# Token slots of a mixture of experts without padding between experts, added up in SBUF accumulators

## The edit

The sorted items now fill tiles of 128 without padding: 2T tiles (`FULL`, 16 and 8). A tile that holds a border between experts is computed once for each expert in it; such a pair of tile and expert is a piece, and there are again S = 2T + 7 of them, each with routing weight 0 on the rows that are not its own. So gather, gate and up, transposes and down run 23 and 15 times as before. The weighted result of a piece is added by VectorE into an accumulator of its tile in SBUF (`y_acc`), whose number VectorE loads into a register. The one-hot rounds run once a tile, 16 and 8 times, at a lag of 10 steps instead of 3, since a tile may get pieces for 7 steps more; the loop has 16 + 10 and 8 + 10 steps, 23 + 3 and 15 + 3 before. ScalarE takes over the copy of the transposed rows (`turned`) and the zeroing of the accumulators. The routing gets a second one-hot table (`in_tile`, for token numbers by tile) and more small operations for the numbers of pieces. A gather now waits for the Silu of an earlier piece, not for its `y_parts`. The accumulators lie over `xn` and `xnt`, which are dead by then.

```diff
-    CODES = S + S % 2
+    FULL = TOP * T
+    PIECES = S + S % 2
+    LAST_OF = E - 1
+    LATE = 2 * PIECES + FULL
+    ZEROED = FULL // TILES
...
-    XT_LEAD, HID_LAG, DOWN_LAG, SUM_LAG = 2, 1, 2, 3
+    XT_LEAD, HID_LAG, DOWN_LAG = 2, 1, 2
+    SPREAD_LAG, DONE_LAG, SUM_LAG = 1 + LAST_OF, DOWN_LAG + LAST_OF, 3 + LAST_OF
...
-    STEPS = range(-XT_LEAD, S + SUM_LAG)
+    STEPS = range(-XT_LEAD, FULL + SUM_LAG)
...
-        xnt = s.sb("xnt", [P, T * P])
+        xnt = c.both[:, TILES:TILES + T, :].rearrange("p t d -> p (t d)")
+        y_acc = c.both[:, 0:FULL, :]
...
-            for j in range(S):
-                if j + AHEAD < S:
-                    if j:
-                        pool.wait_ge(high_done, j)
-                    gather(j + AHEAD)
+            for j in range(S - AHEAD):
+                if j:
+                    pool.wait_ge(silu_done, j)
+                gather(j + AHEAD)
...
+            act.wait_ge(x_stored, 32)
+            act.wait_ge(xnt_ready, 2)
+            act.wait_ge(scores_ready, 2)
+            for lo in range(0, FULL, TILES):
+                tiles = y_acc[:, lo:lo + TILES].rearrange("p t d -> p (t d)")
+                nc.scalar.activation(tiles, c.ident[:, 0:1].broadcast_to([P, TILES * D]), ACT.Copy, scale=0.0).then_inc(acc_done, 1)
             for j in STEPS:
                 if 0 <= j < S:
                     act.wait_ge(both_ready, j + 1)
                     nc.scalar.activation(hid[j % HID_RING][:, 0:HID], p_gate[j % 2][:, 0:HID], ACT.Silu).then_inc(silu_done, 1)
-                x = j + XT_LEAD
-                if x < S:
+                hidden, x = turns(j)
+                if hidden or x:
+                    act.wait_ge(turn_ready, turned_at(j))
+                    at = slice(0 if hidden else HID_PAD, HID_PAD + P if x else HID_PAD)
+                    nc.scalar.activation(turned[j % 3][:, at], p_turn[:, at], ACT.Copy).then_inc(turn_copied, 1)
+                if x:
                     act.wait_ge(turn_copied, turned_at(j))
-                    nc.scalar.activation(x_parts[x % 3][:, 0, :], turned[j % 3][:, HID_PAD:], ACT.Copy).then_inc(x_high, 1)
-                done = j - DOWN_LAG
-                if 0 <= done < S:
-                    if done == 0:
-                        act.wait_ge(weight_at_ready, 1)
-                    act.wait_ge(y_ready, done + 1)
+                    nc.scalar.activation(x_parts[(j + XT_LEAD) % 3][:, 0, :], turned[j % 3][:, HID_PAD:], ACT.Copy).then_inc(x_high, 1)
+                done = j - DONE_LAG
+                if 0 <= done < FULL:
+                    act.wait_ge(acc_done, ZEROED + done + LAST_OF + 1)
                     if done >= SUM_RING:
                         act.wait_ge(summed, done - SUM_RING + 1)
-                    nc.scalar.activation(y_parts[done % SUM_RING][:, 0, :], p_y, ACT.Copy,
-                                         scale=weight_at[:, done:done + 1]).then_inc(high_done, 1)
-            act.wait_ge(summed, S)
+                    nc.scalar.activation(y_parts[done % SUM_RING][:, 0, :], y_acc[:, done, :], ACT.Copy).then_inc(high_done, 1)
+            act.wait_ge(summed, FULL)
...
-            then(nc.vector.tensor_tensor(in_slot[:], c.pack_r["slot_code"][:, 0:CODES].unsqueeze(1).broadcast_to([P, ITEMS, CODES]),
-                                         items.unsqueeze(2).broadcast_to([P, ITEMS, CODES]), ALU.is_equal))
-            own.did(nc.vector.tensor_tensor(
-                slot_value[:], in_slot[:], rows.rearrange("p t k -> p (t k)").unsqueeze(2).broadcast_to([P, ITEMS, CODES]), ALU.mult))
+            then(nc.vector.scalar_tensor_tensor(out=piece_code[:], in0=best_atf[:], scalar=float(P), in1=code[:], op0=ALU.mult, op1=ALU.add))
+            row_codes = rows.rearrange("p t k -> p (t k)").unsqueeze(2)
+            then(nc.vector.tensor_tensor(in_piece[:], c.pack_r["slot_code"][:, 0:PIECES].unsqueeze(1).broadcast_to([P, ITEMS, PIECES]),
+                                         piece_code[:].rearrange("p t k -> p (t k)").unsqueeze(2).broadcast_to([P, ITEMS, PIECES]),
+                                         ALU.is_equal))
+            own.did(nc.vector.tensor_tensor(piece_value[:], in_piece[:], row_codes.broadcast_to([P, ITEMS, PIECES]), ALU.mult))
...
-                nc.vector.tensor_tensor(slot_weight[:, :, n, :], in_slot[:],
-                                        weight_parts[:, n, :].bitcast(F32).unsqueeze(2).broadcast_to([P, ITEMS, CODES]),
+                nc.vector.tensor_tensor(late_values[:, :, n * PIECES:(n + 1) * PIECES], in_piece[:],
+                                        weight_parts[:, n, :].bitcast(F32).unsqueeze(2).broadcast_to([P, ITEMS, PIECES]),
                                         ALU.mult).then_inc(weights_ready, 1)
+            then(nc.vector.tensor_tensor(in_tile[:], c.pack_r["slot_code"][:, 0:FULL].unsqueeze(1).broadcast_to([P, ITEMS, FULL]),
+                                         items.unsqueeze(2).broadcast_to([P, ITEMS, FULL]), ALU.is_equal))
+            nc.vector.tensor_tensor(late_values[:, :, 2 * PIECES:], in_tile[:], row_codes.broadcast_to([P, ITEMS, FULL]), ALU.mult).then_inc(weights_ready, 1)
...
-            nc.vector.tensor_copy(x_index[:], p_table[:, 0:CODES]).then_inc(index_ready, 1)
-            then(nc.vector.tensor_tensor(ended[:], bases[0:1, 1:E].unsqueeze(1).broadcast_to([1, S, E - 1]),
-                                         c.pack_r["slot_at"][0:1, 0:S].unsqueeze(2).broadcast_to([1, S, E - 1]), ALU.is_le))
-            then(nc.vector.tensor_reduce(experts_over[:], ended[:], axis=AX_X, op=ALU.add))
-            nc.vector.tensor_copy(expert[:], experts_over[:]).then_inc(expert_ready, 1)
-            own.did(nc.vector.tensor_copy(token_at[:], p_table[:, 0:CODES]))
+            nc.vector.tensor_copy(x_index[:], p_table[:, 0:PIECES]).then_inc(index_ready, 1)
+            then(nc.vector.tensor_scalar(starts[:], bases[0:1, 1:E], -(P - 1) / 2.0, ROUND, ALU.add, ALU.add))
+            then(nc.vector.scalar_tensor_tensor(out=first_piece[:], in0=starts[:], scalar=ROUND + P * (FULL - 1), in1=c.pack_r["slot_at"][0:1, 1:E],
+                                                op0=ALU.min, op1=ALU.add))
+            then(nc.vector.tensor_tensor(begun[:], first_piece[:].unsqueeze(1).broadcast_to([1, S, E - 1]),
+                                         c.pack_r["slot_code"][0:1, 0:S].unsqueeze(2).broadcast_to([1, S, E - 1]), ALU.is_le))
+            then(nc.vector.tensor_reduce(whose[:, 0, :], begun[:], axis=AX_X, op=ALU.add))
+            then(nc.vector.scalar_tensor_tensor(out=whose[:, 1, :], in0=c.pack_r["slot_at"][0:1, 0:S], scalar=1.0 / P, in1=whose[:, 0, :],
+                                                op0=ALU.mult, op1=ALU.subtract))
+            nc.vector.tensor_copy(piece[:], whose[:]).then_inc(piece_ready, 1)
             dve.wait_ge(weight_table_ready, 1)
-            then(nc.vector.tensor_copy(weight_at[:], p_weight[:, 0:CODES]))
-            nc.vector.tensor_tensor(weight_at[:], weight_at[:], p_weight[:, CODES:2 * CODES], ALU.add).then_inc(weight_at_ready, 1)
+            own.did(nc.vector.tensor_copy(token_at[:], p_weight[:, 2 * PIECES:LATE]))
+            then(nc.vector.tensor_copy(weight_at[:], p_weight[:, 0:PIECES]))
+            nc.vector.tensor_tensor(weight_at[:], weight_at[:], p_weight[:, PIECES:2 * PIECES], ALU.add).then_inc(weight_at_ready, 1)
             dve.wait_ge(weight_at_ready, 1)
             if first:
                 split_weights(3)
             for j in STEPS:
-                nxt = j - 1
-                if 0 <= nxt < S:
+                nxt = j - SPREAD_LAG
+                if 0 <= nxt < FULL:
                     if nxt >= SUM_RING:
                         dve.wait_ge(summed, nxt - SUM_RING + 1)
                     nc.vector.tensor_scalar(spread[nxt % SUM_RING][:], token_codes[:], token_at[:, nxt:nxt + 1], None,
                                             ALU.is_equal).then_inc(spread_done, 1)
-                hidden, x = turns(j)
-                if hidden or x:
-                    dve.wait_ge(turn_ready, turned_at(j))
-                    at = slice(0 if hidden else HID_PAD, HID_PAD + P if x else HID_PAD)
-                    nc.vector.tensor_copy(turned[j % 3][:, at], p_turn[:, at]).then_inc(turn_copied, 1)
                 if 0 <= j < S:
                     dve.wait_ge(silu_done, j + 1)
                     h = hid[j % HID_RING][:, 0:HID]
                     nc.vector.tensor_tensor(h, h, p_up[j % 2][:, 0:HID], ALU.mult).then_inc(mult_done, 1)
-                if x:
+                if turns(j)[1]:
                     nxt = j + XT_LEAD
                     dve.wait_ge(x_high, nxt + 1)
                     parts = x_parts[nxt % 3]
                     nc.vector.tensor_tensor(parts[:, 1, :], turned[j % 3][:, HID_PAD:], parts[:, 0, :].bitcast(F32), ALU.subtract).then_inc(x_low, 1)
                 done = j - DOWN_LAG
                 if 0 <= done < S:
```

(82 more changed lines are left out.)

## What the kernel has to compute

```python
xt = layernorm(x).reshape(B * S, D)                # D = 128
scores = xt @ Wg.T                                 # 8 experts
topk_scores, topk_idx = top_k(scores, 2)
gate = silu(einsum('td,ehd->teh', xt, W1))         # H = 352
up = einsum('td,ehd->teh', xt, W2)
y = einsum('teh,edh->ted', gate * up, W3)
w = einsum('tke,tk->te', one_hot(topk_idx, 8), topk_scores)
out = einsum('te,ted->td', w, y)
x = x + out
```

## The kernel as it stood

| | before |
|---|---|
| median of 3 runs | 333.11 us (331.71 to 346.62) |
| the profiled execution: time, span of its slowest core | 333.07 us, 331.3 us |
| busy: PE, DVE, ACT, POOL | 298.3, 232.9, 162.8, 55.7 us |
| one-hot rounds, L851, both stages: matmuls, busy | 152, 37.8 us |
| `spread` on VectorE, L737 | 38, mean 644 ns |
| copy of the transposed hidden and x rows, VectorE, L743, 128x512 | 32 of 44, median of all 691 ns |
| Silu on ScalarE, L621 | 38, mean 464 ns |
| product on VectorE, L747 | 38, mean 510 ns |
| `x_parts` high on ScalarE, L625 | 38, mean 311 ns |
| `y_parts` low on VectorE, L757 | 38, median 351 ns |
| granted TensorE clock of the cores, mean | 0.910 to 0.935 |

### One profiled run, no edit

One profiled execution on the slowest core, in us unless ns is written; L12 is line 12 of the kernel. 1 busy time (PEld: TensorE's weight loads), 2 busy tenths in 40 slices (PEclk: granted clock), 3 DMA queues, 4 the chain that ended last, 5 costly groups with the idle time before them and its releaser, 6 DMA issues. The chain is left out here.

```text
span 331.3 us, 5807 instructions; the slowest of 8 cores (326.6 to 331.3 us)
## 1 busy us (share of the span) xinstructions
PE 298.3 (90%) x1956; PEld 224.3 (68%) x1956; DVE 232.9 (70%) x603; ACT 162.8 (49%) x337; POOL 55.7 (17%) x73
## 2 busy tenths in 40 slices
PE   7687997999999994877999999999999976899994
PEld 3463584999999982544667666666666543799993
DVE  3558966887778766398988787898960355488782
ACT  2137951333333324488657767676678430234331
POOL 0400026222333000108001103000000003433200
PEclk9799555899999999699999999999999969599998
DMA  7981002010104000003000200200000000311500
GB/s 187 316 303 43 24 8 48 11 25 26 23 18 24 10 2 0 0 1 66 1 0 2 63 2 2 48 19 2 0 2 0 3 32 16 40 19 26 24 2 32
DMA packets 4125, 12.15 MB, mean 37 GB/s; under 512 B 1057, under 2 KB 1698, under 8 KB 3842
## 3 DMA queue, kind: packets, MB, share of 16 engines
q1 hardware_dynamic: 2882, 9.30, 9.6%
q0 software_dynamic: 1216, 2.49, 6.0%
HBM read 9.16 MB, written 1.05 MB: 31 GB/s over the span
## 5 line engine op out<-in xcount | busy, mean ns | idle before, releaser
L1168 DVE TENSOR_REDUCE s_row_max<-s_bank 128x1 f32<-128x512 f32 x128 | 80.6, 683 | 14.0 <-PE s_bank L1297 13.9
L1107 ACT ACTIVATE s_prob<-s_bank 128x512 f32<-128x512 f32 x128 | 69.0, 607 | 30.4 <-PE s_bank L1325 29.7
L1325 PE MATMUL s_bank<-s_q_st,k_pad 128*128 128x256 f32 x256 | 55.2, 305 | 0.8 <-ACT s_whole L1094 0.6
L1325 PEld LDWEIGHTS s_bank<-s_q_st,k_pad 128*128 128x128 f32 x256 | 42.9, 189 | 18.1 <-ACT s_prob L1107 8.9
L1297 PE MATMUL s_bank<-k_pad,s_q_st 128*128 128x512 f32 x128 | 52.4, 422 | 1.9 <-DVE s_row_max L1168 1.5
L593 POOL DMA_INDIRECT f_x_slot<-x_rows,f_x_index x38 | 36.7, 965 | 100.8 <-ACT f_y_parts L633 53.9
L743 DVE COPY f_turned<-f_bank 128x512 f32<-128x512 f32 (+2 forms) x44 | 27.2, 618 | 28.8 <-PE f_bank L832 26.8
L818 PE MATMUL f_bank<-w_high,f_x_parts 128*128 x152 | 40.7, 352 | 1.2 <-issue 0.7
L621 ACT ACTIVATE hid<-f_bank 128x352 f32<-128x352 f32 x38 | 17.6, 464 | 42.2 <-PE f_bank L818 42.0
L851 PE MATMUL f_bank<-f_spread,f_y_parts 128*128 128x512 f32 (+1 forms) x152 | 37.8, 370 | 0.5 <-DVE f_y_parts L757 0.5
L1338 PE MATMUL s_bank<-s_prob,v_all 128*32 128x256 f32 x512 | 34.3, 385 | 0.4 <-ACT s_prob L1107 0.4
(11 more groups left out here) (158 smaller groups left out, 375.3 us busy)
## 6 DMA issues: line engine op xcount, KB each, us to landing
w_in<-in_w_in SPq DMA_DIRECT2D x2, 1408.0 KB, 13.5
w_out<-in_w_out SPq DMA_DIRECT2D x2, 768.0 KB
k_pad<-s_k_st SPq DMA_DIRECT2D x12, 128.0 KB, 2.4
pack_b<-in_pack_b SPq DMA_DIRECT2D x1, 777.0 KB
f_x_slot<-x_rows,f_x_index POOLq DMA_INDIRECT x38, 2.9
x<-in_x SPq DMA_DIRECT2D x2, 256.0 KB, 4.6
x_rows<-xn SPq DMA_DIRECT2D x2, 256.0 KB, 3.2
pack_first<-in_pack_first SPq DMA_DIRECT2D x1, 320.0 KB, 4.2
```

The source lines that it names most:

```text
L1107: nc.scalar.activation(prob[n % (2 * GH)][:].rearrange("p a q -> p (a q)"), e_bank(n)[:], ACT.Exp, scale=SCALE).then_inc(exp_done, 1)
L1168: nc.vector.reduce_max(row_max[u % 2][:, t, h, half:half + 1], p_s[n % RING][:], AX_X).then_inc(max_done, 1)
L1325: last = nc.tensor.matmul(e_bank(n)[:, a * UQ:(a + 1) * UQ], k_pad[g % 2][h][:, first:first + P], q_st[g][:, at:at + UQ], start=True, stop ...
```

## Measured

The kernel now needs 0.7% more time.

The kernel after took 336.0 us (median of 12 runs), the kernel before 333.66 us (median of 12); the ratio of after to before is 1.007, 95% interval 1.0048 to 1.0091. It became slower by 0.7%, where 326.0 us had been forecast.

What follows compares the result with a forecast made beforehand. The prediction took TensorE to bound both loops: 11.1 us saved by fewer rounds, less 1.1 for later gathers and 3.0 for steps without a round, gives 7.0 us: 326.0 us from 333.11, range 322.0 to 332.0.

Steps and rivals of the forecast that it cites:

- TensorE sets the pace: Both loops: TensorE busy all of 30.00 and 9.00 us, VectorE at 80%, ScalarE at 35 to 42%.
- seven rounds fewer at 1.02 and 0.56 us give 11.1 us: One-hot rounds on TensorE: seven fewer per stage, 1.02 us each in f1 and 0.56 in f2, save 11.1 us.
- the register load adds to it; I take 0.15 us a step, 3 us in 20 steps: Steps without a one-hot round: allowance for the barely fitting chain plus register load, 3 us given back.
- The chain from the gate to the next down product: Steps without a round: Silu, ScalarE's copy, x parts and accumulation take about 2.3 us, barely fitting beside 2.0 us of TensorE.
- The strongest rival: Register load stalls VectorE 0.5 us or more in each of 38 pieces: 19 against 10 us, about 342 us; chance 0.06.
- within 2%: Whole kernel: a time within 2% of the kernel before, chance 0.40.
- The weaker rival: TensorE's clock rises later from the thinner start, slowing the kernel; no size or separate chance given.
- Two operations ahead of the index copy cost 1.1 us: VectorE's queue before the first gather: two added operations delay it about 0.8 us in f1, perhaps 0.3 in f2.
- The gathers give nothing, since they landed ahead: Gathers in both loops: released earlier by the change, but worth no time because they already landed ahead.

## Afterwards

### Why the prediction was wrong

The main cause: each piece now needs a number in a register of VectorE, and loading it is 0.57 us of work for VectorE's sequencer right ahead of the accumulation, for which the next down product waits; and TensorE's own load of the expert, 302 + 151 ns, no longer has a one-hot round to hide behind. With both loads out of the loop the kernel took 324.08 us instead of 336.0, and from first to last gate f1 took 57.26 us instead of 62.50 and f2 31.41 instead of 37.54. So the loads ate 11.4 us of the 12.5 us that these two loops would otherwise have gained on the kernel before (64.04 and 37.16 us). With both loads kept, but issued earlier in the step, the two loops were 9.9 us shorter: it was the place of the loads that cost.

Point by point:

- The prediction said that TensorE sets the pace and that seven rounds fewer at 1.02 and 0.56 us give 11.1 us. This stands for the new loop once the loads are out: a step without a round takes 2.08 us (2.0 forecast), and the seven steps that lost their round are 6.5 us shorter than before in f1 (7.1 forecast) and 3.4 us in f2 (3.9 forecast). The whole of f2 is 5.8 us shorter, but the other 2.3 us lie in its first steps and in its last ones, where before waited for gathers; the forecast had nothing for them, and they are luck. It does not stand for the rounds alone: taken out of the kernel before, they gave about 4 us. VectorE was then busy 8.62 of 9.00 us and TensorE's load stood open; which of the two held the steps was not separated.
- The step that failed is "the register load adds to it; I take 0.15 us a step, 3 us in 20 steps". The chain from the gate to the next down product was said to fit barely, and the load was priced by no row. Without the loads the chain did fit, with about 0.1 us to spare. The load put the accumulation off from 0.21 to 0.83 us after the start of the x part, 0.6 us, and so the next down product by 0.5 us in the step that was looked at (69.38 us instead of 68.86). And there is a second load, on TensorE, that the sum didn't have at all: taken out alone it gave back 5.0 us of the loops, VectorE's alone 6.0 us, both 11.4 us, not 3. The cost fell on the steps with no round in both stages and also on f2's steps with a round. Those took 2.75 to 2.8 us instead of 2.55, and again 2.55 with VectorE's load alone taken out.
- The strongest rival named the right mechanism, a load of 0.5 us on VectorE and a chain through the accumulator, and put it at 342 us by charging all 38 pieces, 19 us. The loads cost 11.4 us, since the steps of f1 with a round stayed at 3.0 us: there they fit behind the 1.0 us of the round. The chance for slower by over 2%, 0.06, stood for this rival; what came, 0.7% slower, fell under "within 2%" with its 0.40, but for a reason that the forecast did not give. The load had a price that could have been read: the kernel before has 38 of the same kind on TensorE's queue, 303 + 151 ns each.
- The weaker rival, a later rise of the clock, did not make the kernel slower: TensorE stayed at 1.2 GHz for 5.2 us after the first gate of f1 (4.2 in before) and for 4.8 us after that of f2 (6.0 in before; medians of the cores).
- "Two operations ahead of the index copy cost 1.1 us", 0.8 of it in f1: on the profiled cores, where the operation ahead of them began at 44.05 us in both kernels, the index came at 46.58 us instead of 46.00. But the first gate came only 0.2 us later, at 54.47 us instead of 54.26, since not the gather but VectorE's split of the weights ends that wait, as the first transposition of after shows:

```profile
52.69 0.45 PE L859 MATMUL f_bank<-pack_first,f_x_slot 128*128 128x128 f32 x1 [1.28 <-DVE w_in L675]
```

- "The gathers give nothing, since they landed ahead" missed the first ones of f2: from the index to the first gate it took 6.89 us instead of 5.57, because many rows of the second piece read row 0. With those reads spread over rows it was 5.58 us again.

The profiled executions differ by 2.5 us (medians of the eight cores' spans, 329.3 and 331.8 us). By medians of the parts this is: start to first gate of f1 +0.3, loop of f1 with its tail -1.4, index to gate of f2 +1.3, loop of f2 with what follows +0.7, and from the start of softmax attention to the index of f2 +1.6 us. In that last stretch the attention is unchanged, and the new operations of f2's routing show no cost. The granted clock fell to 1.2 GHz for about 3.4 us between 151 and 159 us on all eight cores of after, and on two of eight before. The cores with that fall took 144.4 to 144.8 us for the stretch in both kernels, those without 142.7 to 143.2 us. With TensorE's load alone out, one core of eight had it, and with both loads out one, so the fall doesn't follow from the pieces as such, and 1.8 us of what the kernel without loads gained as a whole is this and not the loads; what decides the fall was not tried. It is seen in one execution of each kernel, so how much of the 0.7% it makes in the mean stays open.

The Trainium skill, "TensorE: Matmul & The Clock Gate", section "Architectural detail: the array is 16× 32×32, not 1× 128×128", says that TensorE's queue holds 64 instructions while those of ScalarE and VectorE hold 8 in strict order. No run here shows these depths. What the runs show fits them: TensorE's load is hidden where a down product and a round of matmuls stand ahead of the gate (in before it was done 1.4 us before the gate), and comes out where only a down product that had to wait does.

The Trainium skill, "Runtime: NRT & Kernel Launch", section "The ~15µs preamble/postamble breakdown", gives TENSOR_LOAD about 1.3 us, for registers read from HBM at the launch. Here the same instruction reads SBUF and takes 0.30 us (304 ns on VectorE, 302 ns on TensorE), with 0.15 to 0.19 us of register operations behind it; the measured number decides.

### What to carry to other kernels

A run-time address cost its engine's sequencer about half a microsecond here (0.57 us on VectorE, 0.47 us on TensorE). That counts when the load stands right behind the instruction that releases it and right ahead of one that another engine waits for. Issue it at the top of the step, ahead of a wait that is there anyway; here that made the two loops 9.9 us shorter. Before taking work off the pacing engine, ask what ran hidden behind that work, and whether the next engine has room. Here the round hid a load on TensorE, and with seven rounds out and its own work unchanged VectorE was busy 8.62 of 9.00 us. A new chain through a single PSUM buffer has to be priced with its register loads, not with the durations of its arithmetic alone.

### What the runs showed of the hardware

- Idle time put down to "issue" was the mark of both register loads: 16.4 us in front of VectorE's accumulation, 9.4 us in front of the gates (weights and matmuls together). It fell with the loads: with both out, 1.8 us of it was left in front of the gates.
- An indirect gather in which 91 to 124 of 128 rows are the same row of DRAM put the transposition of the second gathered tile 2.42 us after that of the first. With those rows reading rows that differ from partition to partition it was 1.22 us.
- From the start of the unchanged softmax attention to the index of f2, cores differed by one fall of TensorE's granted clock to 1.2 GHz, about 3.4 us long; those with it took 1.3 to 2 us more.
